# Batch 1 of x and U3 loaded over ScalarE's DMA queue instead of SyncE's, in a gated graph network on 8 cores

**Trace summary.** One profiled execution on the slowest core, in us unless ns is written; L12 is line 12 of the kernel. 1 busy time (PEld: TensorE's weight loads), 2 busy tenths in 40 slices (PEclk: granted clock), 3 DMA queues, 4 the chain that ended last, 5 costly groups with the idle time before them and its releaser, 6 DMA issues.

```text
span 118.5 us, 1963 instructions; the slowest of 8 cores (117.6 to 118.5 us)
## 1 busy us (share of the span) xinstructions
PE 110.6 (93%) x581; PEld 93.5 (79%) x581; DVE 81.7 (69%) x150; ACT 60.7 (51%) x101; POOL 8.7 (7%) x17
## 2 busy tenths in 40 slices
PE   4948999999999999999999999999999999999960
PEld 3727888879987787987878978879887789888950
DVE  0369999763999929897249788079785097757572
ACT  3152686679926675258272465480753752275040
POOL 4023200600000000000000000000000000000630
PEclk9999999999999999999999999999999999999998
DMA  1798950000003530015300225100245000254404
GB/s 13 212 268 293 241 129 6 0 3 0 0 0 119 153 82 6 19 69 179 87 0 6 91 94 138 34 0 0 89 127 140 7 0 0 91 168 97 181 21 157
DMA packets 9660, 9.83 MB, mean 83 GB/s; under 512 B 1201, under 2 KB 7089, under 8 KB 9650
## 3 DMA queue, kind: packets, MB, share of 16 engines
q1 hardware_dynamic: 9074, 9.19, 25.4%
q0 software_dynamic: 144, 0.26, 1.3%
q10 hardware_dynamic: 432, 0.26, 0.9%
HBM read 6.04 MB, written 3.67 MB: 82 GB/s over the span
## 4 chain that ended last, share of the span: by engine, by line
PE 86%; DVE 4%; DMA 3%; issue 2%; ACT 1%; POOL 1%; DVEq 1%; SPq 0%; ACTq 0%; POOLq 0%
PE ps_r L314 12%; PE ps_r L315 12%; PE ps_r L316 12%; PE ps_h L316 7%; PE ps_h L315 7%; PE ps_h L314 7%; PE ps_r L402 5%; PE ps_h L402 5%; PE ps_a L315 4%; PE ps_a L316 4%; PE ps_a L314 4%; DMA x_in<-dram_x 3%; PE ps_r L389 2%; PE ps_a L368 1%; PE ps_t L357 1%
## 5 line engine op out<-in xcount | busy, mean ns | idle before, releaser
L315 PE MATMUL ps_r<-a_lo,mat_hi 128*128 128x512 f32 x40 | 15.9, 397 | 0.0
L314 PE MATMUL ps_r<-a_hi,mat_hi 128*128 128x512 f32 x40 | 15.9, 397 | 0.0
L316 PE MATMUL ps_r<-a_hi,mat_lo 128*128 128x512 f32 x40 | 15.8, 395 | 0.0
L845 DVE TENSOR_TENSOR nat_lo<-moved,nat_hi 128x512 fp32r<-128x512 f32 x8 | 5.3, 690 | 14.0 <-ACT nat_hi L656 13.9
L614 ACT ACTIVATE a_hi<-ps_a 128x512 fp32r<-128x512 f32 x12 | 7.0, 603 | 14.8 <-PE ps_a L316 14.8
L636 ACT ACTIVATE z<-ps_r,bias_z 128x512 f32<-128x512 f32 x12 | 8.2, 688 | 9.8 <-PE ps_r L316 9.4
L622 ACT ACTIVATE r<-ps_r,bias_r 128x512 f32<-128x512 f32 x12 | 8.1, 687 | 6.9 <-PE ps_r L316 5.5
L314 PE MATMUL ps_a<-mat_hi,nat_hi 128*128 128x256 f32 x40 | 11.3, 283 | 0.0
L316 PE MATMUL ps_a<-mat_hi,nat_lo 128*128 128x256 f32 x40 | 11.3, 282 | 0.0
L315 PE MATMUL ps_a<-mat_lo,nat_hi 128*128 128x256 f32 x40 | 11.3, 281 | 0.0
L801 DVE TENSOR_TENSOR rh<-r,hT 128x512 f32<-128x512 f32 x12 | 8.2, 687 | 3.0 <-ACT r L622 3.0
(11 more groups left out here) (137 smaller groups left out, 254.0 us busy)
## 6 DMA issues: line engine op xcount, KB each, us to landing
bounce<-blocks SPq DMA_DIRECT2D x10, 256.0 KB, 2.1
moved<-bounce SPq DMA_DIRECT2D x38, 64.0 KB, 2.3
w_nat<-dram_w SPq DMA_DIRECT2D x2, 512.0 KB, 8.9
u_nat<-dram_u SPq DMA_DIRECT2D x2, 256.0 KB, 7.9
x_in<-dram_x SPq DMA_DIRECT2D x1, 512.0 KB, 10.3
dram_out<-y_out SPq DMA_DIRECT2D x1, 512.0 KB, 3.4
dram_out<-y_out SPq DMA_DIRECT2D x3, 128.0 KB, 1.9
x_in<-dram_x SPq DMA_DIRECT2D x2, 128.0 KB, 3.6
```

The costliest lines, as they stand in the source:

```text
L314: pe.matmul(dst, st_hi, mv_hi, start=first, stop=False, skip_group_check=True)
L315: pe.matmul(dst, st_hi, mv_lo, start=False, stop=False, skip_group_check=True)
L316: return pe.matmul(dst, st_lo, mv_hi, start=False, stop=last, skip_group_check=True)
L845: nc.vector.tensor_tensor(chunk(nat_lo[q], k), moved_chunk(q, k), chunk(bits(nat_hi[q][:]), k), ALU.subtract).then_inc(nat_split, 1)
```

**Starting point.**

| | before |
|---|---|
| device time, median of 3 runs (lowest to highest) | 120.75 us (120.65 to 121.02) |
| time of the profiled execution | 120.32 us |
| its span, slowest core (all cores) | 118.5 us (117.6 to 118.5) |
| TensorE busy | 110.6 us, 93% of the span |
| VectorE / ScalarE / GpSimd busy | 81.7 / 60.7 / 8.7 us |
| chain that ended last | TensorE 86%, VectorE 4%, DMA 3% |
| granted TensorE clock, mean of the dies | 0.998, 0.998 |

**Task.**

```python
def _L0_gnn_ref(x, in_mat, out_mat, w3_w, w3_b, u3_w, u3_b, w4_w, w4_b, w5_w, w5_b, u5_w, u5_b):
    h = x
    for _ in range(3):
        a_in = jnp.einsum('nm,bmd->bnd', in_mat, h)
        a_out = jnp.einsum('nm,bmd->bnd', out_mat, h)
        av = jnp.concatenate([a_in, a_out], axis=-1)
        z = jax.nn.sigmoid(_lin(av, w3_w, w3_b) + _lin(h, u3_w, u3_b))
        r = jax.nn.sigmoid(_lin(av, w4_w, w4_b) + _lin(h, u3_w, u3_b))
        hv = jnp.tanh(_lin(av, w5_w, w5_b) + _lin(r * h, u5_w, u5_b))
        h = (1.0 - z) * h + z * hv
    return h

h = jnp.maximum(_layernorm(x, axis=-1), 0.0)        # x: (32, 256, 256) float32
x = x + _L0_gnn_ref(h, adj, adj, ...)               # adj: (256, 256), the same for both
```

**Patch.** Two loads move from SyncE's program to the head of ScalarE's, ahead of its first wait: batch 1 of group 0 of x, and U3. They signal the same semaphores as before. The two tiles of batch 0, the adjacency and all later loads stay on SyncE's queue, in the same order.

```diff
             for n in range(NCH):
                 sp.dma_start(x_in[0][:, n], x[0][:, n]).then_inc(x0_loaded[n], 16)
             sp.dma_start(adj_nat[:], adj_t).then_inc(loaded["adj"], 16)
-            sp.dma_start(x_in[0][:, NCH:RB], x[0][:, NCH:RB]).then_inc(x0_loaded[2], 16)
-            sp.dma_start(u_nat["u3"][:], weights["u3"]).then_inc(loaded["u3"], 16)
             sp.dma_start(w_sum["w3"][:], weights["w3"][:, 0:KC]).then_inc(loaded["w3"], 16)
...
+
+            act.dma_start(x_in[0][:, NCH:RB], x[0][:, NCH:RB]).then_inc(x0_loaded[2], 16)
+            act.dma_start(u_nat["u3"][:], weights["u3"]).then_inc(loaded["u3"], 16)
 
             act.wait_ge(neg_half_ready, 1)
             nc.scalar.activation(warm[:], neg_half[:, 0:1], ACT.Sigmoid)
```

**Effect.** Slower: a run takes 2.0% more time than it did.

| | before | changed |
|---|---|---|
| device time, median of 4 runs (lowest to highest) | 120.88 us (120.65 to 121.08) | 123.51 us (123.02 to 125.52) |
| ratio to before, 95% interval | | 1.020 (1.0152 to 1.0247) |
| time of the profiled execution | 120.32 us | 123.92 us |
| its span, slowest core (all cores) | 118.5 us (117.6 to 118.5) | 122.1 us (119.3 to 122.1) |
| granted TensorE clock, by core | 0.992 to 1.000 | 0.971 to 1.000 |

The change costs about 2.5 us, 2.0% (1.8 to 3.0 us by the interval).

The account below looks back on a forecast made before the run. The start was taken as bound by the second tile's and the adjacency's arrivals; the adjacency's 1.1 us less 0.1 us to spare gave 1.0 us on TensorE's chain, so 120.75 + 1.0 = 121.7 us, range 120.8 to 122.8.

Parts of the forecast that it names:

- the two arrivals: Kernel start: second tile of batch 0 ends VectorE's wait at 5.22 us, adjacency ends ScalarE's at 7.03 us; delays reach the end.
- nothing could be won: ScalarE rounds U3 at 9.13 us, VectorE takes batch 1 at 9.17 us, straight behind previous work, so earlier loads gain nothing.
- the tiles would come 0.6 us late: First tiles of batch 0: 0.6 us late, about half of the upper bound of 1.0 to 1.2 us.
- the bound: First tiles: with even sharing, their 256 KB wait for 256 KB more, at most about 1.0 to 1.2 us.
- the half: Tiles and adjacency: about half of each upper bound taken, since the slow early slice has room a second queue can fill.
- the adjacency would come 1.1 us late: Adjacency load: 1.1 us late, less 0.1 us to spare, giving 1.0 us on TensorE's chain.
- even-sharing bound of 2.0 to 2.4 us: Adjacency: if both queues share evenly, it waits for 512 KB more, at most about 2.0 to 2.4 us.
- a longer pause of TensorE might lower its clock: TensorE behind its warm-up: a longer pause could lower the granted clock and enlarge the loss; no size or own chance given.
- the rows of one core stood for the chip: Kernel start: the forecast used single arrival times, 5.22 us and 7.03 us, and gave no spread over cores.

**Why the prediction was wrong.**

The main cause of the loss of about 2.5 us: batch 1 and U3 on a second queue go ahead of the two first tiles and the adjacency, which everything waits for, and on the cores that set the time they bring no added rate. Between 3 and 6 us the slowest core moved 0.65 MB both before and after; SyncE's share of it fell to 0.25 MB. With the tiny bias loads in their place on ScalarE's queue the ratio to before is 1.002 (0.9975 to 1.0070), with the 512 KB it is 1.020.

- **That the two arrivals bound the start, and pass on in nearly full size: right.** From the second tile to the low part of batch 0, which releases TensorE, it is 5.26 us before and 5.25 us after, and from there on nothing makes the delay up: all eight cores before, and six of eight after, end 107.9 to 108.2 us behind the start of that low part.
- **That nothing could be won, because batch 1 and U3 were never waited for: right.** VectorE and ScalarE take both straight behind their previous work in the slowest core of either kernel. On two other cores before, ScalarE did wait 1.2 us for U3, but their spans were no longer for it (118.0 and 117.9 us).
- **That the tiles would come 0.6 us late, half of an upper bound of 1.0 to 1.2 us: wrong, and the step that failed.** On the slowest core it was 2.90 us (5.22 to 8.12), beyond the bound. Two things were wrong in it.
  - First, the bound took the two queues to share by bytes, so that 256 KB would pass ahead of the tiles. All 512 KB did. The tiles' packets are 1 KB, batch 1's and U3's 2 KB, and the sharing was nearer by packets: between 3 and 6 us 212 packets with 0.40 MB passed on ScalarE's queue of the slowest core, and 244 with 0.25 MB on SyncE's. At 0.65 MB in 3 us, 0.52 MB take 2.4 us. The rest of the 2.90 us is not explained; when the second tile landed (8.1 us), SyncE's own queue had moved 0.69 MB, before (5.1 us) it was 0.36 MB, so later loads had passed the tile's last packets too. With the same two loads cut to packets of 1 KB, 288 packets of theirs with 0.26 MB had passed on one core beside 303, and over the cores the tiles came at 4.3 to 6.4 us instead of 5.9 to 8.1. The Trainium skill ("DMA: Bandwidth & Descriptors", section "Queues, rings and completion order") says that each DMA engine goes round the queues that hold work for it and drains a whole packet of one before it switches, a packet there being a group of descriptors. The 212 beside 244, counted in single row pieces, agree with such turns. They are not the whole rule here: with the two loads issued only after the tiles had landed, at 4.16 us, one packet of theirs had moved by 9 us beside 777 of SyncE's queue. Whether loads issued earlier go first, on either queue, no run separates.
  - Second, the half rested on idle room in the DMA that a second queue would fill. On the slowest core there was none: 0.65 MB in those 3 us, with one queue or with two. On the four cores whose loads began early there was some: they moved 0.83 to 0.93 MB in the first 6 us, where the seven such cores before had moved 0.67 to 0.81. Yet their tiles too came later than the bound allows, at 5.9 to 6.3 us against 4.0 to 4.6. By 9 us the average core had moved 1.55 MB, before 1.61. The same page of the Trainium skill ("Rules for kernel authors") says that spreading loads over the issuing engines adds no bandwidth, since all run on the same 16 engines; the trace of the slowest core and the sums by 9 us agree, the first 6 us of the four early cores do not.
- **That the adjacency would come 1.1 us late: too small.** It was 2.24 us (7.03 to 9.27), inside the even-sharing bound of 2.0 to 2.4 us that the forecast had halved. That bound taken whole would have given some 123 us, near the measured time, but only by luck: on the slowest core the tiles were later still and hid the adjacency. It is a loss in its own right: with the packets cut to 1 KB one core had its second tile at 4.37 us, none late, but TensorE waited 1.68 us for the adjacency, which landed at 8.5 us, and the low part began 1.36 us later than on the slowest core before. The time of that kernel was 123.81 us, no better.
- **That a longer pause of TensorE might lower its clock: named, but not in the sum.** The pause grew from 1.44 to 3.77 us on the slowest core, and the granted clock fell to 0.50 (1.2 GHz) between 12 and 15 us. That is 0.87 us of the 3.6 us between the two profiled spans; the tile's arrival is 2.90 us of it, and 0.2 us come back later. It is not the main cause: with nine more warm-up matmuls the clock stayed at 0.995 or above on every core of the profiled execution, and the time was 123.36 us, 1.017 of before (1.0105 to 1.0239).
- **That the rows of one core stood for the chip: too narrow.** The time is that of the slowest of eight cores, and the second queue spread them: spans of 117.6 to 118.5 us became 119.3 to 122.1 us. The wide end are the cores whose loads begin late. Four of eight had moved 0.05 MB or less by 3 us and have spans of 121.0 to 122.1 us; the other four, with 0.12 to 0.20 MB, have 119.3 to 119.6 us. Before, the one late core was only 0.2 us above the next. With U3 alone moved, seven cores of the trace stayed at 119.2 to 119.6 us and a late one had 122.0 us; the time was 123.93 us. Why some cores begin late is open.

**What to carry to other kernels.**

Before a load goes to a second queue, ask what the first queue is carrying at that moment: on the slowest core the second queue added no bytes, so loads that are not waited for only delayed those that were. Compare the row sizes too, since here the queue with the larger packets got the larger part of the bytes (0.40 of 0.65 MB). Look at every core, as the cores whose loads begin late lost most. The order on a single queue was doing work here: it kept the two tiles and the adjacency ahead of everything else, and holding the moved loads back instead let the other weights pass batch 1, at 128.45 us.

**What the runs showed of the hardware that was not expected.**

- Two queues whose loads were issued together moved packets in nearly equal numbers whatever their size: 244 and 212 with 1 and 2 KB, 303 and 288 with 1 KB on both.
- 146 small packets, 0.01 MB in all, on a second queue beside the tiles cost them little or nothing: the second tile came at 4.1 to 4.9 us, before at 4.0 to 5.2.
- A load issued late on the emptier queue is not quick: 256 KB issued at 4.16 us beside the weights of the other queue took 9.2 us to land, against 5.4 us in its old place, and by 9 us one packet of its queue had moved beside 777.
- With U3 alone moved, one core's second tile came at 8.46 us in one execution and the others' at 5.3 to 5.9 us, with the same program on all; the slow core was not always the same one.
- With both loads moved, exactly one core of each of the pairs 0 and 1, 2 and 3, 4 and 5, 6 and 7 began its loads late, in each of three traces (0.05 MB or less by 3 us, the other core 0.12 to 0.21).
